# Residual add and statistics folds of the attention stage on GpSimd instead of VectorE

## The diff under test

GpSimd now does the add of xn to x (`xadd`, 8 pieces of 512 columns) and both folds for the next sub-block (`fold`, 7 pieces each) in sub-blocks 0 to 13; the last two keep the add on VectorE, and the folds for the last stay there too. GpSimd takes them in a fixed order between the stores of the weight units. Unit numbers shift by one. VectorE's four ternary units of a sub-block stand at its start (two, from the sub-block before), ahead of the first value add, and behind the sixth gated product (before: two at the start, behind the second and behind the fifth product). ScalarE rounds and casts the first unit in the query projection, where it cast one before; its second square comes one copy earlier.

```diff
--- before.py
+++ after.py
@@ -41,7 +41,9 @@
 def tern_unit(i, k):
 
 
-    u = 4 * (i - THETA_SUB - 1) - 1 + k
+
+
+    u = 4 * (i - THETA_SUB - 1) + k
     return u if 0 <= u < NUNIT else None
 
 
@@ -407,7 +409,9 @@
                 e.dma_start(wkn[:, 2 * c:2 * c + 2, :], bass.AP(wk_n, 2 * c * 128 * D, src)).then_inc(s_wqk[c], 16)
             for nm, dst, src in (("wg", wgs, wg_t), ("wo", wos, wo_t)):
                 e.dma_start(dst[:], bass.AP(src, 0, [[D, 128], [128 * D, DC], [1, D]])).then_inc(s_w[nm], 16)
-            for u in range(NUNIT):
+            def store_unit(u):
+                if u is None:
+                    return
                 if u == NUNIT - 1:
                     e.wait_ge(s_cast, NUNIT)
                     e.wait_ge(s_xm, 16 * 2)
@@ -415,6 +419,42 @@
                         e.dma_start(xb[:, :, t * SUB:(t + 1) * SUB], cols(xmid, t)).then_inc(s_fx0[t], 16)
                 e.wait_ge(s_tern, u + 1)
                 e.dma_start(unit_out(u), wt[u % 2][:]).then_inc(s_wst[u % 2], 16)
+
+            def xadd(i, c0, c1):
+                e.wait_ge(s_xn, i + 1)
+                for c in range(c0, c1):
+                    e.tensor_tensor(xf[i % 2][:, c, :], xf[i % 2][:, c, :], xns[i % 2][:, c, :],
+                                    ALU.add).then_inc(s_xadd, 1)
+
+            def fold(j, k):
+                n = 6 * (2 * (j - 1) + k)
+                if k == 0:
+                    e.wait_ge(s_x[j % 2], 64 * ((j + 1) // 2))
+                    e.wait_ge(s_xn, j)
+                    e.wait_ge(s_stat, 2 * j)
+                else:
+                    e.wait_ge(s_sq, 2 * j)
+                    e.wait_ge(s_fold, 2 * j - 1)
+                src = (xf[j % 2], sq)[k]
+                for c in range(4):
+                    e.tensor_tensor(f4[:, c, :], src[:, c, :], src[:, 4 + c, :], ALU.add).then_inc(s_f4, 1)
+                for c in (0, 1):
+                    e.wait_ge(s_f4, n + 3 + c)
+                    e.tensor_tensor(f4[:, c, :], f4[:, c, :], f4[:, 2 + c, :], ALU.add).then_inc(s_f4, 1)
+                e.wait_ge(s_f4, n + 6)
+                e.tensor_tensor(foldb[k][:], f4[:, 0, :], f4[:, 1, :], ALU.add).then_inc(s_fold, 1)
+
+            for i in range(nsub - 1):
+                store_unit(tern_unit(i - 1, 2))
+                store_unit(tern_unit(i - 1, 3))
+                if i < nsub - 2:
+                    xadd(i, 0, 4)
+                store_unit(tern_unit(i, 0))
+                if i < nsub - 2:
+                    fold(i + 1, 0)
+                    fold(i + 1, 1)
+                    xadd(i, 4, 8)
+                store_unit(tern_unit(i, 1))
 
             def load_x(j):
                 e.wait_ge(s_fcen, 8 * j)
@@ -947,8 +987,7 @@
             e.activation(cdiff[:], mask[:], AF.Exp, bias=0.0, scale=1.0).then_inc(s_mexp, 1)
             for i in range(nsub):
                 last2 = i == nsub - 2
-                tp, tq, tr, ts = (tern_unit(i, k) for k in range(4))
-                tn = tern_unit(i + 1, 0)
+                tq, tr, ts, tp = (tern_unit(i, k) for k in range(4))
 
                 def absolute(k):
                     if abs_unit(i, k) is not None:
@@ -957,11 +996,13 @@
                 for do in range(DC):
                     e.wait_ge(s_p, 8 * i + do + 1)
                     e.copy(qs[:, do, :], pb[do % 4][:]).then_inc(s_pe, 1)
-                    if do == 0 and tp is not None:
-                        cast_unit(tp)
                     if do == 1:
                         absolute(0)
-                    if do in ((1, 2) if last2 else (4, 6)) and i >= 1 and i + 1 < nsub:
+                        if tq is not None:
+                            round_unit(tq)
+                    if do == 6 and tq is not None:
+                        cast_unit(tq)
+                    if do in ((1, 2) if last2 else (4, 5)) and i >= 1 and i + 1 < nsub:
                         square1(i + 1, 0 if do in (1, 4) else 1)
                 if i >= 1:
                     vcopy("1", i, 0)
@@ -973,9 +1014,9 @@
                     vcopy("21", i, 0)
                     absolute(1)
                     absolute(2)
-                    if tq is not None:
-                        round_unit(tq)
-                        cast_unit(tq)
+                    if tr is not None:
+                        round_unit(tr)
+                        cast_unit(tr)
                     if last2:
                         fsquares(0, 0)
                     vcopy("21", i, 1)
@@ -987,24 +1028,22 @@
                         square1(1, 1)
                     if do in (1, 3, 5):
                         absolute(3 + do // 2)
-                    if do == 1 and tr is not None:
-                        round_unit(tr)
-                    if do == 3 and tr is not None:
-                        cast_unit(tr)
+                    if do == 3 and ts is not None:
+                        round_unit(ts)
                     if do == 5 and ts is not None:
-                        round_unit(ts)
+                        cast_unit(ts)
                     if do == FST_DO and last2:
                         means(0, 0)
                         fsquares(0, 1)
                 if i + 1 < nsub:
                     mean_sq(i + 1)
                     absolute(6)
-                    if ts is not None:
-                        cast_unit(ts)
+                    if tp is not None:
+                        round_unit(tp)
                     rstd1(i + 1)
                     absolute(7)
-                    if tn is not None:
-                        round_unit(tn)
+                    if tp is not None:
+                        cast_unit(tp)
                 if last2:
                     means(0, 1)
                     rows_rstd(0)
@@ -1141,10 +1180,10 @@
                 e.tensor_tensor(f4[:], src[:, 0:4, :], src[:, 4:8, :], ALU.add).then_inc(s_f4, 1)
 
             def fold2(j, k):
-                n = 2 * (j - 1) + k
-                e.wait_ge(s_f4, 2 * n + 1)
+                n = 12 * (nsub - 2) + 2 * k
+                e.wait_ge(s_f4, n + 1)
                 e.tensor_tensor(f4[:, 0:2, :], f4[:, 0:2, :], f4[:, 2:4, :], ALU.add).then_inc(s_f4, 1)
-                e.wait_ge(s_f4, 2 * n + 2)
+                e.wait_ge(s_f4, n + 2)
                 e.tensor_tensor(foldb[k][:], f4[:, 0, :], f4[:, 1, :], ALU.add).then_inc(s_fold, 1)
 
             def fold_x(j):
@@ -1172,7 +1211,7 @@
                 e.wait_ge(s_rstd, j + 1)
                 if j >= 2:
                     e.wait_ge(s_g, 8 * (j - 1))
-                    e.wait_ge(s_xadd, j - 1)
+                    e.wait_ge(s_xadd, 8 * (j - 1))
                 e.tensor_tensor(xns[j % 2][:], xc[:], rows(rows_r, DC), ALU.mult).then_inc(s_xn, 1)
 
             def fold_a(j, t, k, c):
@@ -1378,10 +1417,10 @@
                 xfb = xf[i % 2]
                 last2 = i == nsub - 2
                 last = i == nsub - 1
-                mid = 1 <= i < nsub - 2
-                tp, tq, tr, tl = tern_unit(i, 0), tern_unit(i, 1), tern_unit(i, 2), tern_unit(i - 1, 3)
+                tl, tp, tq, tr = tern_unit(i - 1, 2), tern_unit(i - 1, 3), tern_unit(i, 0), tern_unit(i, 1)
                 e.wait_ge(s_xn, i + 1)
-                e.tensor_tensor(xfb[:], xfb[:], xns[i % 2][:], ALU.add).then_inc(s_xadd, 1)
+                if i >= nsub - 2:
+                    e.tensor_tensor(xfb[:], xfb[:], xns[i % 2][:], ALU.add).then_inc(s_xadd, 8)
                 if i == 0:
                     value_weights()
                 for u in (tl, tp):
@@ -1392,15 +1431,13 @@
                     fold_sq(i + 1)
                 if i >= 1:
                     vsums(i)
-                    if mid:
-                        fold4(i + 1, 0)
+                    if tq is not None:
+                        ternary(tq)
                     if last:
                         fquarter(0, 0)
                     vadd("11", i, 0)
                     if last2:
                         fold_a(0, 0, 0, 0)
-                    if mid:
-                        fold2(i + 1, 0)
                     vadd("11", i, 1)
                     if last2:
                         fold_a(0, 0, 0, 1)
@@ -1408,8 +1445,6 @@
                         fcenter(0, 1, 0)
                     vadd("12", i, 0)
                     vadd("22", i, 0)
-                    if mid:
-                        fold4(i + 1, 1)
                     if last2:
                         fold_b(0, 0, 0)
                         fold_c(0, 0, 0)
@@ -1418,8 +1453,6 @@
                         fnorm(0, 1, 0)
                     vadd("12", i, 1)
                     vadd("22", i, 1)
-                    if mid:
-                        fold2(i + 1, 1)
                     if last:
                         fnorm(0, 1, 1)
                 e.wait_ge(s_S, i + 1)
@@ -1436,13 +1469,7 @@
                     e.wait_ge(s_O, 8 * i + dc + 1)
                     e.wait_ge(s_ge, 8 * i + dc + 1)
```

(10 more changed lines are left out.)

## The program it belongs to

```python
def _layernorm(x, axis=-1, eps=1e-5):
    m = jnp.mean(x, axis=axis, keepdims=True)
    v = jnp.var(x, axis=axis, keepdims=True)
    return (x - m) / jnp.sqrt(v + eps)
...
        C = CHUNK
        nc = T // C
        Q = x @ W_q.T
        K = x @ W_k.T
        V = x @ W_v.T
        ...
        S = jnp.einsum('bncd,bnkd->bnck', Qc, Kc) * mask
        O = jnp.einsum('bnck,bnkd->bncd', S, Vc).reshape(B, T, D)
        gate = jax.nn.sigmoid(x @ W_g.T)
        out = gate * O @ W_o.T + x
        return out
...
        def _ternary(w):
            scale = jnp.maximum(jnp.mean(jnp.abs(w)), 1e-08)
            w_t = jnp.clip(jnp.round(w / scale), -1.0, 1.0)
            return w + jax.lax.stop_gradient(w_t - w)
        ...
        h = jnp.einsum('bsd,fd->bsf', x, _ternary(W1)) + b1
        h = jax.nn.gelu(h, approximate=False)
        out = jnp.einsum('bsf,df->bsd', h, _ternary(W2)) + b2
        return out

    x = L0_attn_x
    x = x + _L0_attn_ref(_layernorm(x, axis=-1), ...)
    x = x + _L0_ffn_ref(_layernorm(x, axis=-1), ...)
    return x
```

## Where the time went without the edit

| | |
|---|---|
| time, median of 3 runs | 2560.88 us (2560.83 to 2561.37) |
| time of the profiled execution | 2560.96 us |
| its span on the slowest core | 2559.4 us |
| TensorE busy | 2516.9 us (98%) |
| VectorE busy | 1719.3 us (67%) |
| ScalarE busy | 1318.6 us (52%) |
| GpSimd busy (issues of DMA) | 81.9 us (3%) |
| TensorE busy, 500 to 560 us | 59.23 of 60 us |
| VectorE busy, 500 to 560 us | 46.81 of 60 us |
| ScalarE busy, 500 to 560 us | 38.42 of 60 us |
| one add of xn to x on VectorE (128x4096 float32) | 4.4 us, 16 times |
| first step of a fold on VectorE (128x2048 float32 out) | 2.3 us, two in a sub-block |

### Its profile

The page is one execution under the profiler, slowest core; times in us unless marked ns, Lnnn a source line. Parts: engine busy times, 40 slices in busy tenths (PEclk is TensorE's granted clock), DMA queues, the critical chain, the costliest instruction groups (busy, mean ns, idle before and its releaser), DMA issues.

```text
span 2559.4 us, 41710 instructions; the slowest of 8 cores (2554.1 to 2559.4 us)
## 1 busy us (share of the span) xinstructions
PE 2516.9 (98%) x12209; PEld 1160.0 (45%) x12388; DVE 1719.3 (67%) x2420; ACT 1318.6 (52%) x1848; POOL 81.9 (3%) x122
## 2 busy tenths in 40 slices
PE   8999999999999999999999999999999999999999
PEld 3444444444444444444444444444444444444444
DVE  2766668777778776757757757657657667667544
ACT  3466656566666344463563553553553643653542
POOL 1000000000000000000000000000000000000000
PEclk9999999999999999999999999999999999999999
DMA  9655636556666213226325325334334434423322
GB/s 180 184 181 192 205 121 168 145 158 161 159 163 154 73 53 104 82 86 187 89 87 169 107 81 156 115 92 140 121 95 142 127 96 125 143 88 118 121 92 95
DMA packets 108873, 330.01 MB, mean 129 GB/s; under 512 B 8690, under 2 KB 25586, under 8 KB 100466
## 3 DMA queue, kind: packets, MB, share of 16 engines
q1 hardware_dynamic: 81426, 236.11, 30.2%
q0 software_dynamic: 27232, 91.23, 14.0%
HBM read 272.78 MB, written 65.01 MB: 132 GB/s over the span
## 4 chain that ended last, share of the span: by engine, by line
PE 92%; DVE 3%; DMA 2%; issue 2%; ACT 0%; DVEq 0%; SPq 0%; ACTq 0%
PE pb L742 30%; PE pv L711 13%; PE psm L711 9%; PE stsq L711 9%; PE pb L667 8%; PE pb L634 7%; PE pb L599 6%; PE pv L581 3%; DMA xmid<-xmo 2%; PE pb L581 1%; PE pv L615 1%; PE pv L654 1%; PE stsq L581 1%; DMA xf<-x_t 1%; PE pb L482 1%
## 5 line engine op out<-in xcount | busy, mean ns | idle before, releaser
L742 PE MATMUL pb<-hop,wur 128*128 128x512 bf16 x3496 | 779.7, 379 | 4.3
L742 PEld LDWEIGHTS pb<-hop,wur 128*128 128x128 fp8e4 x3576 | 349.7, 98 | 423.0 <-issue 6.5
L711 PE MATMUL pv<-xop,wur 128*128 128x512 f16 x1536 | 386.2, 379 | 1.7 <-DVE t L1526 0.5
L711 PE MATMUL psm<-xop,wur 128*128 128x512 f16 x1024 | 262.6, 379 | 0.2 <-ACT h L1038 0.2
L711 PE MATMUL stsq<-xop,wur 128*128 128x512 f16 x1024 | 262.8, 379 | 0.0
L634 PE MATMUL pb<-xns,wgs 128*128 128x512 bf16 x1007 | 238.2, 379 | 0.9
L711 PEld LDWEIGHTS pv<-xop,wur 128*128 128x128 fp8e4 x1536 | 146.3, 97 | 189.7 <-issue 21.5
L667 PE MATMUL pb<-qs,wos 128*128 128x512 bf16 x992 | 221.1, 379 | 5.5 <-DVE qs L1438 2.7
L599 PE MATMUL pb<-xns,wa 128*128 128x512 bf16 x1008 | 223.0, 379 | 0.8
L1549 DVE TENSOR_TENSOR hop<-hop,h 128x512 bf16<-128x512 bf16 x128 | 54.4, 425 | 220.4 <-ACT h L1038 220.4
L1587 DVE TENSOR_TENSOR acc<-pb,acc 128x512 f32<-128x512 f32 x223 | 152.8, 688 | 46.3 <-PE pb L742 42.1
(11 more groups left out here) (200 smaller groups left out, 3176.0 us busy)
## 6 DMA issues: line engine op xcount, KB each, us to landing
wur<-wq SPq DMA_DIRECT2D x256, 448.0 KB, 4.4
stg<-wu_t SPq DMA_DIRECT2D x64, 1024.0 KB, 7.0
xf<-x_t SPq DMA_DIRECT2D x64, 512.0 KB, 4.6
out_t<-acc POOLq DMA_DIRECT2D x31, 1024.0 KB, 7.9
xmid<-xmo SPq DMA_DIRECT2D x16, 1024.0 KB, 10.1
xr<-xmid POOLq DMA_DIRECT2D x32, 512.0 KB, 6.9
wq<-wt POOLq DMA_DIRECT2D x32, 448.0 KB, 6.4
xb<-xmid POOLq DMA_DIRECT2D x7, 2048.0 KB, 22.3
```

The lines of the kernel that those rows point to most:

```text
L711: mm = e.matmul(bank[:], w[:, OP[P], kc, :], xop[:, OP[P], kc, :], start=(P in (1, 2, 5) and kc == 0), stop=(kc == 3), skip_group_check=True)
L742: mm = e.matmul(bank[:], wur[unit_2(q, k // 4) % RING][:, OP[P], k % 4, :], hop[:, k, OP[P], :], start=(P in (1, 2, 5) and k == 0), stop=( ...
```

## Expected

The prediction took TensorE to set the pace in the sixteen attention sub-blocks. From 2561 us it added 6.4 and 5.6 us for two delays and took off 6 us: 2567 us, range 2557 to 2588 us.

## On the chip

Change in run time: +1.6%.

The changed kernel takes 2603.05 us (median of 4 runs) against 2561.12 us before: the ratio is 1.0162, interval 1.0142 to 1.0182, so 42 us slower. One of the four runs of the changed kernel (2774.65 us), and one of the first experiment (2990.86 us), had the cores of one die at a lower clock; the ratios leave such runs out.

A forecast was written before the change was run, and what follows sets the result against it.

The forecast's parts named there:

- At most 6.6 us can come back: Attention sub-blocks: TensorE's waits for value copies (4.7 us) and gated products (1.9 us) limit the gain to about 6.6 us.
- The way to a faster kernel: Attention sub-blocks: folds gone, value adds come at once and both TensorE waits vanish, 2554 us; chance of faster 0.10.
- The ternary unit waits for its cast: Before the first value add: the unit, behind ScalarE's cast, delays the copy of stsq 0.8 us in eight sub-blocks, 6.4 us.
- The later unit delays the last products: Behind the sixth product: the last two end later, about 0.7 us reaches the output projection in eight sub-blocks, 5.6 us.
- Minus 6 us: Attention sub-blocks: old waits for products fall partly away and some of the two delays hides, 6 us taken off.
- the same two chains: Attention sub-blocks: the chains to the copy of stsq and to the last products, predicted to cost 6.4 and 5.6 us.
- GpSimd's pieces come in time: Before the statistics matmuls: fourteen fold pieces, estimated 1.1 us each, fit in some 19 us; pieces of 1.6 us would not.

The follow-up runs named there:

- the first experiment: Against the changed kernel, weight units and stores went back to the old schedule; GpSimd kept the add of xn and both folds: 2646.97 us, ratio 1.0331.

## Review

### Why the prediction was wrong

In a sub-block VectorE first makes four value sums (sums of parts of the normalized x), then value adds; ScalarE copies value products out (the value copy), and TensorE needs all three for its next value products. The `xmo` adds end a sub-block; their result is stored as `xmid`, and the value sums of the next wait for this store.

The main cause of the 42 us is the place of the weight units in sub-blocks 5 to 12, where 24.8 us were lost; 16.7 us of these come back when the units go back. One ternary unit (the clipping and combining of a block of weights on VectorE, 2.5 us) came to stand ahead of the first value add of a sub-block, for which TensorE soon waits. With the new unit schedule alone, and all adds on VectorE, the kernel took 2628.76 us (+68). With the changed kernel's folds kept off the value sums it took 2592.75 us, and with the old unit schedule on top of that 2575.78 us: 17.0 us back. Moving one ternary unit behind the value adds, and nothing else but its store, brought 11.4 us. The second cause is contention between VectorE and GpSimd: a wait that keeps the folds behind the value sums brought 10.3 us, all of it in sub-blocks 1 to 4 and 13. The two shares hold in this order alone: with the old unit schedule and without that wait the kernel took 2646.97 us, since the new place of the units had also kept the folds of sub-blocks 5 to 12 off the value sums. With both causes mended 15 us stayed. Of these 7.8 us lie in sub-blocks 5 to 12, where a ternary unit beside GpSimd's add took up to 6.1 us instead of 2.5, and 3.0 us in sub-block 13, where the value sums wait for a store of `xmid` that runs beside earlier loads: with the add of xn back on VectorE, and the loads later, sub-block 13 took 57.88 us as before (57.87). About 3 us more lie in sub-block 0; it took 1.9 to 5.9 us more in every kernel with folds on GpSimd, and why stays open.

Point by point:

- *At most 6.6 us can come back, since TensorE is busy 59 of 60 us.* Nothing came back, so the bound was not put to the test. The way to a faster kernel, that the value adds come at once when the folds are gone, failed: the fold step that left the place ahead of the first value add took 2.3 us, and the unit that came there 2.5 us.
- *The ternary unit waits for its cast, stands ahead of the first value add and so delays the value copy by 0.8 us in each of eight sub-blocks, 6.4 us.* This term was mis-sized: in sub-blocks 5 to 12 TensorE's wait for that copy grew from 4.6 to 18.9 us, by 14.3 us. The path by the cast held in four of them (5, 9, 11, 12), where the wait was 1.4 to 2.5 us; my own times put the copy 1.3 us later (537.36 to 538.7 us), and I booked 0.8 without a reason. In the other four (6, 7, 8, 10) the cast was over, and the unit stood behind value sums that came late: there the wait was 1.9 to 3.5 us. I took the times of one sub-block of before, in which the value sums began 11.4 us after the last `xmo` add. In others they began up to 12.7 us after it before the change, and now up to 14.4 us, since they wait for the store of `xmid`.
- *The later unit delays the last products, 5.6 us.* Right to the figure: the waits for gated products grew from 6.0 to 11.6 us, in each of the eight sub-blocks from 0.2 to 0.9 us.
- *Minus 6 us, as the old waits fall away and some of the delay hides.* This was the step that failed first: I took it off without a row, and nothing hid. The old waits were the same two chains, which the change made longer.
- *GpSimd's pieces come in time and otherwise cost nothing.* They came in time (1.16 to 1.32 us each, one wait of 1.7 us), and they cost. That they stand beside VectorE's operations on the same memory was not in the sum. Value sums took 5.7 to 8.3 us instead of 2.9 in sub-blocks 1 to 4 and 13, which grew by 14.8 us; 11.5 us of that came back when the folds were kept behind the sums, and 2.8 us in sub-block 13 when the add went back to VectorE too. The Trainium skill (SBUF — State Buffer, Who interferes with whom) says it: "A DVE instruction with two SBUF inputs contends with a GpSimd instruction that reads SBUF". By that rule, the trace agrees: the value adds, with one input in PSUM, stayed at 0.68 us, and the sums, with both in SBUF, did not.
- *The clock.* The forecast left it at full speed. It was below 1.00 in six of the 20 us stretches of the attention stage: 0.97 and 0.95 in the first 40 us, and 0.91, 0.91, 0.91 and 0.74 later. One less each of the later four, times 20 us and summed, is 10.6 us, an estimate. With the 28.1 us by which the waits grew (18.5 for the value copy, 5.6 for the products, 4.0 for the value sums) this makes 38.7 of the 40 us that were lost behind sub-block 0.

That 2603 us lay outside the range of 2557 to 2588 us came thus from the size of the first delay, from the 6 us taken off, from the contention that was left out, and from the lower clock that came with the waits.

### What to carry to other kernels

Work that moves to an idle engine is not free where it slows the operations beside which it runs, as two value sums took 9.76 us instead of 1.29 beside a fold here: list, for the stretch where it will run, the VectorE operations with two inputs in SBUF that someone waits for, and start GpSimd's run behind them. Time freed on an engine is worth something only in the place of the order where it was short: VectorE idled 9.4 us and then held up TensorE with 2.5 us of units put behind the idle time. Before a unit is put into a chain, look at the latest arrival of that chain's inputs over all sub-blocks, not at one of them. An engine that is freed also starts its transfers earlier: ask which store that someone waits for they will run beside.

### What was not expected of the hardware

GpSimd's back-to-back pieces held up VectorE for a whole run, not for one instruction: with the folds on GpSimd and the units in their old places, two value sums took 9.76 us instead of 1.29 while seven fold pieces kept nearly their usual length, 4.93 us for the first four. Just behind that, with squares as input, the two engines took turns: four pieces 5.64 us instead of 4.49 and each value sum 1.45 us instead of 0.69. An operation with one input was slowed too: the first of a ternary unit took 1.02 us instead of 0.68 as GpSimd passed from a fold to its add. What decides between these ways stays open.

The granted clock fell behind some waits of TensorE: after the one of 3.54 us at 681 us four matmuls took 1.87 us instead of 1.03, the lower level (1.2 GHz) of the two, and the stretch shows 0.91. A wait of 3.5 us in sub-block 6, near 430 us, left it at 1.00, and so did every wait before the change, of up to 1.5 us in sub-blocks 1 to 15 and up to 5.4 us in sub-block 0. What makes the difference stays open.
